# Matmuls with unread results in seven idle gaps of TensorE, in a two-layer graph network

**Trace summary.** How to read it: one execution, slowest core, us unless ns; L and a number is a source line. 1 busy time by engine, 2 the same in 40 slices (tenths; PEclk the granted TensorE clock), 3 DMA queues, 4 the chain that set the end, 5 groups by cost and what they waited for, 6 DMA issues and landing times.

```text
span 965.3 us, 21922 instructions
## 1 busy us (share of the span) xinstructions
PE 888.1 (92%) x9497; PEld 732.2 (76%) x9497; DVE 711.9 (74%) x1273; ACT 598.7 (62%) x867; POOL 53.0 (5%) x79
## 2 busy tenths in 40 slices
PE   3799999999999999795999999999999999888775
PEld 3799999999954455334898999999999999744332
DVE  6677898989950000277799999999999999665565
ACT  3666687787830001265678989888888888533231
POOL 1622221000000000000000100000000000000000
PEclk9899999999999999797999999999999999999998
DMA  8799999960202113110001010501000000021321
GB/s 158 67 129 104 105 116 129 113 105 2 66 25 43 44 55 109 66 53 29 2 19 30 2 30 3 145 6 30 4 27 7 24 7 8 11 78 55 109 75 34
DMA packets 93808, 53.64 MB, mean 56 GB/s; under 512 B 8792, under 2 KB 89232, under 8 KB 93712
## 3 DMA queue, kind: packets, MB, share of 16 engines
q0 software_dynamic: 33920, 16.79, 21.1%
q1 hardware_dynamic: 59792, 35.46, 13.1%
HBM read 89.94 MB, written 12.62 MB: 106 GB/s over the span
## 4 chain that ended last, share of the span: by engine, by line
DVE 34%; PE 19%; issue 4%; DMA 1%; ACT 0%; SPq 0%; DVEq 0%
DVE uw L1009 19%; PE gbanks L1158 6%; DVE uw L1018 6%; PE gbanks L1177 3%; PE gbanks L1178 3%; DVE m16c L995 2%; DVE m16c L993 2%; PE gbanks L1125 2%; PE gbanks L1109 2%; DVE att L1041 2%; PE gbanks L1191 1%; PE gbanks L1194 1%; DVE att L1038 1%; DVE xh L964 1%; DMA m16c<-h1t_d 0%
## 5 line engine op out<-in xcount | busy, mean ns | idle before, releaser
L1158 PE MATMUL gbanks<-xh,uw 128*128 128x129 f16 x6144 | 370.4, 221 | 12.5 <-ACT uw L912 12.5
L1158 PEld LDWEIGHTS gbanks<-xh,uw 128*128 128x128 bf16 x6144 | 359.2, 98 | 25.1 <-ACT uw L912 13.8
L912 ACT ACTIVATE uw<-uw,kb 128x512 int16<-128x512 bf16 x512 | 327.6, 711 | 58.0 <-DVE uw L1009 46.3
L1009 DVE TENSOR_TENSOR uw<-m16c,nrow 128x2048 bf16<-128x2048 uint16 x192 | 234.5, 1222 | 10.0 <-PE gbanks L1158 9.1
L664 PE MATMUL banks<-hx,w 128*128 128x129 f32 x2048 | 230.6, 276 | 2.7 <-DVE w L556 2.7
L664 PEld LDWEIGHTS banks<-hx,w 128*128 128x128 f32 x2048 | 230.4, 193 | 3.0 <-issue 3.0
L556 DVE SCALAR_TENSOR_TENSOR w<-rel,scal,mask 128x1024 f32<-128x1024 f32 x128 | 163.1, 1281 | 28.9 <-PE banks L664 18.4
L355 ACT ACTIVATE rel<-rrow,scal 128x1024 f32<-128x1024 f32 x96 | 116.9, 1235 | 28.0 <-DVE w L556 28.0
L671 PE MATMUL banks<-mask,h 128*128 128x512 fp8e4 x512 | 112.8, 383 | 0.0
L671 PEld LDWEIGHTS banks<-mask,h 128*128 128x128 f16 x512 | 50.5, 99 | 60.8 <-issue 2.3
L1018 DVE TENSOR_SCALAR uw<-uw,kb 128x512 int16<-128x512 bf16 x256 | 84.6, 352 | 4.5
(11 more groups left out here) (147 smaller groups left out, 555.8 us busy)
## 6 DMA issues: line engine op xcount, KB each, us to landing
mask<-in_adj_t POOLq DMA_DIRECT2D x64, 256.0 KB, 39.5
nrow<-row_d SPq DMA_DIRECT2D x8, 384.0 KB, 3.7
xs<-in_x SPq DMA_DIRECT2D x8, 256.0 KB, 5.4
xg<-in_x SPq DMA_DIRECT2D x4, 512.0 KB, 6.8
x_d<-xg SPq DMA_DIRECT2D x4, 512.0 KB, 7.2
xg<-h_d SPq DMA_DIRECT2D x8, 256.0 KB, 3.5
sup_d<-st SPq DMA_DIRECT2D x8, 256.0 KB, 2.0
h1t_d<-h1t SPq DMA_DIRECT2D x8, 256.0 KB, 2.1
```

The costliest lines, as they stand in the source:

```text
L912: act.activation(uw[:, k, jt, :].bitcast(I16), uw[:, k, jt, :], ACT.Relu, bias=kb[:, k, j:j + 1]).then_inc(va_done, 1)
L1009: v.tensor_tensor(uw[:, k, :, :].rearrange("p j (t i) -> p j t i", i=P), m16[:, n % 2, :, :].rearrange("p j (t i) -> p j t i", i=P), nrow[ ...
L1158: last = pe.matmul(acc[c % 2][:, it, k * F1:(k + 1) * F1], uw[:, k, jt, it * P:(it + 1) * P], xh[:, k, j, part, :], start=j == 0 and k == ...
```

**Starting point.**

| | us |
|---|---|
| median of 3 runs | 961.54 |
| lowest, highest | 960.78, 964.69 |
| profiled execution, own time | 967.0 |
| profiled execution, span | 965.3 |
| TensorE matmul busy | 888.1 (92%) |
| VectorE busy | 711.9 (74%) |
| ScalarE busy | 598.7 (62%) |

**Reference program.**

```python
h = relu(layernorm(x))
# layer 0
h_ = h @ W.T
scores = (h_ * attn_src).sum(-1)[None, :] + (h_ * attn_dst).sum(-1)[:, None]
s = where(scores > 0, scores, 0.2 * scores) * mask          # mask = adj > 0
e = exp(s - max(s, axis=1)) * mask
x = x + elu(e / (sum(e, axis=1) + 1e-08) @ h_)
h = relu(layernorm(x))
# layer 1
dn = diag(adj);  A = adj - diag(dn)
support = A @ h
edge = gru_cell(support, h, edge_Wih, edge_Whh, edge_bih, edge_bhh)
att = 0
for i in range(3):
    hW = h @ gat_W[i]
    hp = (A > 0) @ hW;  hm = (A < 0) @ hW
    e_plus = leaky_relu(concat([hp, hm], 1) @ a[i])[:, 0]
    att = att + (softmax(where(A > 0, e_plus[None, :], -9e15), axis=1) * A) @ hW
node = gru_cell(att / 3, h, node_Wih, node_Whh, node_bih, node_bhh)
x = x + dn[:, None] * edge + dn[:, None] * node
```

**Patch.**

`unread(n, at, ...)` issues n float32 products of 128 x 128 by 128 x 128 into a bank that is free at that point, with no wait before them and no semaphore after them. It is called in seven places, with 33, 10, 12, 11, 6, 22 and 14 products, each time right before the place where TensorE waits (the 11 stand at the end of the first block, the 6 at the start of the second). Nothing reads the results, and nothing else in the kernel is changed.

```diff
@@ -632,8 +632,13 @@
                                          h0t[:, q % 2, k * P:(k + 1) * P], w0tu[:, :], start=True, stop=True)
                     last.then_inc(h_done, 1)
 
+                def unread(n, at, of):
+                    for _ in range(n):
+                        pe.matmul(at[:, 0:P], of[:, :], of[:, :], start=True, stop=True)
+
                 pe.wait_ge(w0_in, 64)
                 pe.matmul(bank[6][:, 0:2], w0_s[:, :], att_s[:, :], start=True, stop=True).then_inc(u_done, 1)
+                unread(33, bank[7], w0_s)
                 pe.wait_ge(id_ready, 2)
                 turn(0)
                 pe.wait_ge(u_ready, 1)
@@ -645,12 +650,14 @@
                 for k in range(H):
                     last = pe.matmul(bank[1][:, k:k + 1], gwt[:, k, :], ga[:, k:k + 1], start=True, stop=True)
                 last.then_inc(wa_done, 1)
+                unread(10, bank[7], ident)
                 pe.wait_ge(exp_out, 1)
                 for t in range(Q2):
                     last = pe.matmul(bank[6 + t // Q][:, t % Q * P:(t % Q + 1) * P], rcol[:, t:t + 1].to_broadcast([P, P]),
                                      ident[:, :], start=True, stop=True)
                 last.then_inc(r_wide, 1)
                 pe.transpose(bank[0][0:T, 0:P], rcol[:, :], ident[:, :]).then_inc(r_turned, 1)
+                unread(12, bank[5], ident)
 
                 pe.wait_ge(kept, NG)
                 for c in range(C1):
@@ -709,6 +716,7 @@
                         for k in range(Q):
                             last = pe.transpose(bank[1 + q % 2][:, k * P:(k + 1) * P], xg[:, q % 2 * Q + k, :], ident[:, :])
                         last.then_inc(ht_turned, 1)
+                unread(11, bank[3], ident)
 
         with ExitStack() as back:
             JG = Q
@@ -1125,6 +1133,11 @@
                     pe.matmul(banks[:, 4 + j % 4, 0:H * F], hv[:, q % 2, k * P:(k + 1) * P], gw,
                               start=True, stop=True).then_inc(wh_done, 1)
 
+                def unread(n, at):
+                    for _ in range(n):
+                        pe.matmul(at[:, 0:P], ident[:, :], ident[:, :], start=True, stop=True)
+
+                unread(6, banks[:, 2, :])
                 pe.wait_ge(pw_ready, 1)
                 for j in range(T):
                     if j < T // 2:
@@ -1132,6 +1145,7 @@
                         exponents(0, 2 * j + 1)
                     mixed(j)
 
+                unread(22, banks[:, 2, :])
                 pe.wait_ge(rows_ready, 1)
                 for n in range(NU):
                     c, r = divmod(n, G2)
@@ -1187,6 +1201,7 @@
                     if n:
                         pe.wait_ge(hn_read, n)
                     else:
+                        unread(14, banks[:, 1, :])
                         pe.wait_ge(att_ready, C * Q)
                     pe.matmul(wide(gate_h), wh[:, 2, :], hid, start=True, stop=True).then_inc(hn_done, 1)
                     if n:
```

**Outcome.** The kernel needs nearly the same time, 0.48% less.

| | before | after |
|---|---|---|
| median of 8 runs, us | 964.14 | 959.25 |
| lowest, highest, us | 960.78, 967.80 | 957.67, 961.80 |
| profiled execution, own time / span, us | 967.0 / 965.3 | 957.72 / 955.9 |
| mean granted clock over the span | 0.972 | 0.983 |
| TensorE matmul busy, us | 888.1 | 903.0 |

The ratio is 0.9952 with a 95% interval of 0.9932 to 0.9973: 4.9 us less by the medians, faster by about half a per cent. The two spans differ by 9.4 us, twice as much. The kernel before, at a median of 961.54 in its first three runs, is at 964.14 with five more.

The account below looks back on a forecast made before the run. TensorE was taken to set the pace around the seven gaps, at half clock after each. Gains of 8.8 + 2.0 less 1.5 us overrun made 9.3 us, a little taken off for slack: 953.0 us, range 949.0 to 958.5.

Parts of the forecast that it names:

- the two middle places: Slow stretches at 403 us, with the one just before it, and at 450.4 us: half comes back, 2.2 and 2.0 us.
- the first gap: Clock rises while the 33 products run; first-layer products, about 3.5 us too long, give perhaps 2 us, VectorE being nearly full.
- the factor products: Slow stretch of 3.6 us from 34.87 us at clock 0.56: half comes back, about 1.5 us.
- the start of layer 0's products: Slow stretch of 3.4 us from 41.3 us at clock 0.52: half comes back, about 1.6 us.
- the overruns: The 12, 22 and 14 unread products outlast their gaps by some tenths, costing about 1.5 us in all.
- the last gap: Slow stretch at 844 us, clock 0.50 over 844 to 847: half comes back, 1.5 us.
- The other side: Clock rises late or still falls; the 33 take 16 us in a 9.4 us gap; 965 us; no chance of its own.

**Why the prediction was wrong, though it named the mechanism.**

**What made the kernel faster.** The unread products keep TensorE at 2.4 GHz where work resumes on it after a wait. From 392 to 403 us the granted clock was 0.53 in a second trace of the kernel before, and it is 1.00 from 388 to 400 us after; from 446 to 454 us it was 0.57 and is 1.00 from 440 to 450. At the start of the head projections the same instructions take little more than half the time; a product of the row exponents and a head projection before (start, duration, instructions), then the same two after:

```profile
403.08 1.04 PE L1109 MATMUL gbanks<-mask,pw_w 128*32 128x512 fp8e4 x8
404.05 1.65 PE L1125 MATMUL gbanks<-uw,m16c 128*128 128x384 f32 x2
```

```profile
397.53 0.62 PE L1117 MATMUL gbanks<-mask,pw_w 128*32 128x512 fp8e4 x8
398.08 0.91 PE L1133 MATMUL gbanks<-uw,m16c 128*128 128x384 f32 x2
```

Those two places carry most of the gain: from the transposes at the end of the support sums to the end of the attention products, three traces without the calls there (the 11, 6 and 22 products) took 441.7, 443.0 and 442.7 us, and five with them 438.8, 438.6, 438.3, 438.4 and 438.1 us, 4.3 us less by the medians. The last four calls alone gave a ratio of 0.9936 (0.9914 to 0.9958), the first three alone 0.9973 (0.9956 to 0.9990). The Trainium skill (TensorE: Matmul & The Clock Gate, "What's actually happening") puts it as "the default state is throttled, and activity releases the throttle"; these traces agree, 0.53 against 1.00 at the start of the same stage.

**What was predicted.** 953.0 us within 949.0 to 958.5, from a sum of 9.3 us less; measured were 959.25 us and 4.9 us less (ratio 0.9952, 0.9932 to 0.9973). The direction was right. The terms for the two middle places, the start of the head projections and of the attention products (2.2 and 2.0 us, from half the length of the slow stretches), came out at 4.3 us. The step that failed is the part ahead of them: for the first gap, the factor products and the start of layer 0's products 2.0 + 1.5 + 1.6 = 5.1 us were counted, less some overrun, and 1.7 us came. With the middle that makes 6.0 us; the medians of the times gave 4.9 us, and 6.4 us (964.5 less 958.15) when the same kernel was run again. The starting point of the sum was off as well, the overruns were smaller than counted, and the worth of the last gap stayed open.

**The start.** The prediction took its sum off 961.54 us, the median of three runs. With eight runs the kernel before is at 964.14, and in 49 further executions of it at 964.65, none of them below 962.3: the three runs were fast ones by bad luck. That makes 2.6 of the 6.25 us between forecast and result; the other 3.65 us are the size of the gain, 8.54 forecast (961.54 less 953.0) and 4.89 measured. The profiled execution, at 967.0 us, stood 5.5 us over the median that was used, and that was in view: the slow stretches were read from a slower execution than those that gave the start. From 964.14 the same forecast is 955.6 with a range up to 961.1 us, which would have held the 959.25.

**The first gap: 2.0 us were counted, and by the medians nothing came.** The slow first-layer products lasted until about 24 us in the trace that was read (the prediction read 23), and the last first-layer products started at 30.84 us. In two more traces without the 33 products the clock rose at about 20 us and they started at 28.91 and 28.95; in five traces with them at 29.03 to 29.43. With the 33 products TensorE only waits longer: 1.86 us ahead of 18.97 us, and 0.95 us for ScalarE ahead of 21.44 us, so the faster products buy nothing. The trace that was read was the odd one of three. Of the same effect the Trainium skill says on that page ("What's actually happening") that one kernel shows different numbers of slow matmuls from run to run; here they ended at 20 us twice and at 24 us once.

**The factor products and layer 0: 1.5 and 1.6 us were counted, about 1.0 us came of each.** From the start of the factor products to that of layer 0's products three traces without the 10 and 12 products took 6.40, 5.89 and 5.68 us, the five with them 4.89 or 4.90: 1.0 us less by the medians. From there to the transposes at the end of the support sums, at about 390 us, the three took 352.2, 351.4 and 351.6 us, four of the five 350.5 or 350.6 and one 348.9. It is the four that have a slow stretch in the support sums. Where the first score products run (32 instructions of three columns, 3.6 us, TensorE busy by the records all through), the clock fell at their end or right behind them: 0.57 over 340 to 344 us in the first of these traces, and it costs the 1.7 us between 350.55 and 348.87. It fell so in four of five traces with the calls and in one of three without. All in all the transposes came 1.7 us earlier by the medians (390.2 to 388.6). That more executions have this stretch with the calls than without is five traces against three, and not more than that, and why it comes is open.

**The last gap: 1.5 us were counted, and they can be lost again in the next gap.** With the 14 products the GRU stage resumes at full clock at 834 us, and then TensorE waits 3.1 to 3.3 us at 853 us, the clock falls there, and the products behind take 1.9 us instead of 1.02 until 862 us. From the first product after the last chunk's wait, over this gap, to the product behind the one after it, both traces of all seven took 39.4 and 40.0 us, those without the 14 products 38.0, 39.0, 39.0 and 39.8. With 12 more products in the gap at 853 us the slow stretch is gone, that length is 36.1 us, and the kernel takes 955.72 us, ratio 0.9900 (0.9878 to 0.9921), against 0.9952 and 0.9933 with seven. With the last four calls alone the clock stayed up in that gap without help (36.3 us in its trace), and without the 14 products it fell there once in four traces; why it falls in some executions and not in others was not settled. Nor is this one gap the whole account. The stage has six such gaps of about 3 us, and in every trace a slow stretch lies behind three or four of them. From the stage's first transposes to the kernel's last ones it took 122.6, 123.6 and 126.7 us with the 14 products and 124.8, 125.4, 125.6 and 126.0 without; with the 12 more it took 122.5. That is 1.9 us less by the medians, but the two groups overlap, and the times do not tell either: without the 14 products the ratio was 0.9946 (0.9924 to 0.9967). So what they bring is open.

**The overruns** (unread products that end after the wait that they fill) were smaller than the 1.5 us forecast. One product was taken at 0.26 us; at full clock they took 0.23 to 0.25 (22 of them 5.07 us, 10 of them 2.48). The factor products start 4.0 us behind the last first-layer products without the 10 products (4.03, 4.01) and with them (4.03, 4.02), and the work behind the wait for the last chunk's sums starts 7.2 us behind the GRU stage's first transposes in all traces, with the 14 or without. At the border of the two blocks the 11 and 6 products hold up the first exponents (5.5 us behind the transposes without them, 6.0 to 6.8 with them), but the first head projections wait for their weights in any case: 8.0 to 8.4 us behind the transposes without the products, 8.1 to 8.9 with them.

**The other side** (clock rises late, 965 us) did not come: the 33 products took 9.4 us, about 0.28 us each on average, and 9.0 to 10.6 us in the other traces. They did start at half pace (10 instructions from 5 to 7 us, 11 from 7 to 9, then 20 from 9 to 11), but ended in time, and the factor products behind the next gap took 2.05 us and not 3.55.

**What to carry to other kernels.**

In this kernel filling TensorE's gaps paid where TensorE set the pace behind them (4.3 us at two places); where it waited for ScalarE soon after, nothing came, and where a like gap followed, part could be lost there. Before counting the slow stretches of one trace as gain, compare the profiled execution's own time with the median (967.0 against 961.54 us here), take more than three runs for a gain of less than one per cent, and take a second trace to tell which stretches are always there. The mean granted clock of a span told the loss only roughly: over executions of one kernel a lower clock went with a longer span, but two traces went the other way (0.972 with 965.3 us, 0.969 with 963.8 us).

**What the runs showed of the hardware that was not expected.**

- The same instructions in the same order had their slow stretches at different places: three traces of the unchanged front gave the transposes at 393.5, 390.2 and 390.2 us.
- The clock fell with TensorE busy by the records in every microsecond, at the end of 32 instructions of three columns each or right behind them: 0.57 over 340 to 344 us. With the first three calls alone, the same instructions ran there without a fall.
- The granted clock reads 1.00 from 15 to 20 us in the second trace of the kernel before, where eight matmul records take 1.95 us instead of 1.06. There the durations tell the level, the clock column does not. The Trainium skill (TensorE: Matmul & The Clock Gate, "Seeing it yourself") warns that the clock's events in a trace have been seen to be unreliable; this trace agrees, 1.00 beside 1.95 us. Busy time and granted clock:

```profile
15.00:20.00 5.00, 4.36 (x20) 3.75 (x19) 4.68 (x23) 2.85 (x8) 1.00 (x2) 1.00 1.19 96
```
